# Gated attention and expert layer, two batches per core: the second batch's transposed scores before the first's last quad of sums, and the residual copied into PSUM

### What does this kernel compute?

```python
def proj(x, W, b):
    return (x @ W.T + b).reshape(B, S, H, Dk).transpose(0, 2, 1, 3)       # 16 heads of 8
v, k, q = proj(ctx, Wv, bv), proj(ctx, Wk, bk), proj(layernorm(x), Wq, bq)
scores = jnp.einsum('bhqd,bhkd->bhqk', q, v) / jnp.sqrt(jnp.float32(Dk))
scores = jnp.where(mask == 0, jnp.float32(-1000000000.0), scores)
attn = jax.nn.softmax(scores, axis=-1)
attr_value = jnp.einsum('bhqk,bhkd->bhqd', attn, k)
x = x + tanh(g_xattn) * (attr_value.transpose(0, 2, 1, 3).reshape(B, S, H * Dk) @ Wo.T + bo)
# router: sigmoid(layernorm(x) @ gate.T), best group of 4, top 2 of its experts, weights normed
# experts: relu(layernorm(x) @ up.T) ** 2 @ down.T, weighted; shared expert likewise
x = x + tanh(g_ffn) * (routed + shared)
```

### What does the change do?

The residual is no longer put into PSUM by products with the identity and the centring matrix: ScalarE copies x plus the gated output bias (`xb`) into `nat`, and its centred transpose (`xbT`) into `cT`, and only the 8 router columns still take a product. The key bias is added by VectorE where the keys are placed, which ScalarE did as a plain copy, so the product `bo_ps` goes. The product that made the folded weights shrinks from 136 to 10 columns, and GpSimd makes the centred ones (`wall_c`). In TensorE's queue the second batch's transposed scores and the subtraction of its maximum come before the first batch's last quad of sums; the fourth quad's mask for batch 1 comes from a VectorE copy, not a product. The weights' load grows by 257 columns.

```diff
@@ columns
-    ... ("bq", 1), ("bv", 1), ("bk", 1), ("bo", 1), ("gates", 2), ...
+    ... ("bq", 1), ("bv", 1), ("gates", 2), ...
-WO_COLS, WO_WIDTH = columns((("wo", P), ("woT", P), ("gate", EXPERTS), ("gate_b", EXPERTS)))
+WO_COLS, WO_WIDTH = columns((("wo", P), ("woT", P), ("gate", EXPERTS), ("bo", 1), ("gate_b", EXPERTS),
+                              ("bk_rows", P), ("bo_rows", P)))
@@ PSUM
-        wall_ps = bank(4, 2 * P, NAT)
-        bo_ps = bank(1, 0, 1)
+        wall_ps = bank(4, 2 * P, SIDE)
-            n = (3, 7)[j]
+            n = (3, 2)[j]
@@ gpsimd
+            pool.wait_ge(s_keys, LOCAL)
             only_queries(0)
+            pool.wait_ge(s_bo_rows, 1)
+            pool.wait_ge(s_q_scaled, LOCAL)
+            pool.tensor_tensor(xb[:, :, 0:P], x_mask_sb[:, :, 0:P].bitcast(F32),
+                               bo_rows[:, :].unsqueeze(1).to_broadcast([P, LOCAL, P]), ALU.add).then_inc(s_xb, 1)
             pool.wait_ge(s_max16, 1)
             only_queries(1)
-            pool.wait_ge(s_tanh, 1)
-            pool.wait_ge(s_wo, 16)
-            pool.tensor_scalar(wall[:, 0:P], wo_c("woT"), tanh_g[:, 0:1], None, ALU.mult).then_inc(s_woT, 1)
+            pool.wait_ge(s_gate, 1)
+            pool.tensor_scalar(bo_gated[:, :], neg_bo, tanh_g[:, 0:1], None, ALU.mult).then_inc(s_bo, 1)
             pool.wait_ge(s_bo, 1)
             pool.wait_ge(s_xcT, 2)
-            pool.tensor_scalar(xbT[:, :, :], xcT[:, :, :], bo_all[:, 0:1], None, ALU.add).then_inc(s_xbT, 1)
+            pool.tensor_scalar(xbT[:, :, :], xcT[:, :, :], bo_gated[:, 0:1], None, ALU.subtract).then_inc(s_xbT, 1)
+            pool.tensor_scalar(wall[:, 0:P], wo_c("woT"), tanh_g[:, 0:1], None, ALU.mult).then_inc(s_woT, 1)
+            pool.wait_ge(s_woT, 1)
+            pool.wait_ge(s_wall, 1)
+            pool.tensor_scalar(wall_c[:, :], wall[:, 0:P], wall_mean, None, ALU.add).then_inc(s_wall_c, 1)
@@ scalar
+            def seed_sums(j):
+                act_e.wait_ge(s_xb, 1)
+                act_e.wait_ge(s_probs, GROUPS * (j + 1))
+                act_e.activation(nat_ps(j), xb[:, j, :], ACT.Copy).then_inc(s_nat_seed, 1)
+                act_e.wait_ge(s_xbT, 1)
+                act_e.activation(cT_ps(j), xbT[:, j, :], ACT.Copy).then_inc(s_cT_seed, 1)
...
-            copy_keys(0)
-            copy_keys(1)
+            act_e.activation(bo_rows[:, :], wo_c("bo_rows"), ACT.Copy, scale=tanh_g[:, 0:1]).then_inc(s_bo_rows, 1)
             copy_xcT(1)
             copy_rstd(1)
-            act_e.activation(neg_gate, gate_ps, ACT.Copy, scale=-1.0).then_inc(s_gate, 1)
-            seed_mask_T(0, 0)
+            act_e.activation(side[:, 0:EXPERTS + 1], gate_ps, ACT.Copy, scale=-1.0).then_inc(s_gate, 1)
             act_e.wait_ge(s_wall_ps, 1)
             act_e.activation(wall[:, P:], wall_ps, ACT.Copy, scale=tanh_g[:, 0:1]).then_inc(s_wall, 1)
             add_query_bias(1)
-            seed_mask_T(0, 1)
-            seed_mask_T(0, 2)
+            for g in range(SEEDED):
+                seed_mask_T(0, g)
...
             for g in range(GROUPS):
                 exponentials(0, g)
+            seed_sums(0)
             for g in range(GROUPS):
                 exponentials(1, g)
             router_exp(0)
+            seed_sums(1)
             copy_x1(0)
@@ tensor
-            def residual(j):
-                pe.matmul(nat_ps(j), xbT[:, j, :], frame[:, 0:NAT], start=True, stop=False)
-                pe.matmul(cT_ps(j), centre, xbT[:, j, :], start=True, stop=False)
+            def route_residual(j):
+                pe.wait_ge(s_nat_seed, j + 1)
+                pe.matmul(nat_ps(j, P, EXPERTS), xbT[:, j, :], neg_gate, start=False, stop=False, skip_group_check=True)
 
             def project_out(j):
                 pe.wait_ge(s_attn, j + 1)
-                pe.matmul(nat_ps(j), attnT[:, j, :], wall[:, 0:NAT], start=False, stop=True).then_inc(s_nat, 1)
-                pe.matmul(cT_ps(j), wall[:, NAT:], attnT[:, j, :], start=False, stop=True).then_inc(s_cT_ps, 1)
+                pe.matmul(nat_ps(j), attnT[:, j, :], wall[:, 0:NAT], start=False, stop=True, skip_group_check=True)\
+                    .then_inc(s_nat, 1)
+                pe.wait_ge(s_cT_seed, j + 1)
+                pe.matmul(cT_ps(j), wall_c[:, :], attnT[:, j, :], start=False, stop=True, skip_group_check=True)\
+                    .then_inc(s_cT_ps, 1)
...
             sum_over_keys(0, 0)
+            sum_over_keys(0, 1)
+            pe.wait_ge(s_probs, 3)
             transpose_max(1)
-            pe.wait_ge(s_probs, 2)
-            pe.wait_ge(s_woT, 1)
-            pe.matmul(bo_ps, wall[:, 0:P], first_c("bk"), start=True, stop=True).then_inc(s_bo_ps, 1)
-            sum_over_keys(0, 1)
             sum_over_keys(0, 2)
-            pe.wait_ge(s_maxT[1], 1)
-            put_mask_T(1, SEEDED)
-            sum_over_keys(0, 3)
             pe.wait_ge(s_q_only, 2)
             pe.wait_ge(s_seed, SEEDED + 2)
-            pe.wait_ge(s_seed_dve, 1)
+            pe.wait_ge(s_seed_dve, 2)
             for g in range(GROUPS):
                 second_scores(1, g)
+            pe.wait_ge(s_maxT[1], 1)
             subtract_max(1)
+            sum_over_keys(0, 3)
             pe.wait_ge(s_xbT, 1)
-            residual(0)
+            route_residual(0)
+            pe.wait_ge(s_wall_c, 1)
             project_out(0)
             for g in range(GROUPS):
                 sum_over_keys(1, g)
-            residual(1)
+            route_residual(1)
@@ vector
+            for j in range(LOCAL):
+                place_keys(j)
...
             split_max(1)
+            for g in range(2, GROUPS):
+                seed_mask_T(1, g)
             dve.wait_ge(s_maxT_ps, 2)
             dve.tensor_copy(maxT[:, 1, :], maxT_ps(1)).then_inc(s_maxT[1], 1)
-            dve.tensor_copy(second(1, 2).rearrange("p (i q) -> p i q", q=P),
-                            mask_add[:, 1, :].unsqueeze(1).to_broadcast([P, IN_GROUP, P])).then_inc(s_seed_dve, 1)
-            dve.wait_ge(s_bo_ps, 1)
-            dve.wait_ge(s_tanh, 1)
-            dve.scalar_tensor_tensor(bo_all[:, :], first_c("bo"), tanh_g[:, 0:1], bo_ps, ALU.mult, ALU.add).then_inc(s_bo, 1)
             invert(0)
             divide(0)
```

More of the change, by code:

```diff
@@ L42 @@
 NAT = P + EXPERTS
+SIDE = EXPERTS + 2
 ROW = PAD + EXPERTS + PAD + 2
@@ L57 @@
 FIRST_COLS, FIRST_WIDTH = columns((
-    ("ctx", LOCAL * P), ("wv", P), ("bq", 1), ("bv", 1), ("bk", 1), ("bo", 1), ("gates", 2),
+    ("ctx", LOCAL * P), ("wv", P), ("bq", 1), ("bv", 1), ("gates", 2),
     ("head_scale", IN_GROUP), ("head_rows", IN_GROUP), ("pad", 2)))
 QK_COLS, QK_WIDTH = columns((("wq", P), ("wk", P)))
-WO_COLS, WO_WIDTH = columns((("wo", P), ("woT", P), ("gate", EXPERTS), ("gate_b", EXPERTS)))
+WO_COLS, WO_WIDTH = columns((("wo", P), ("woT", P), ("gate", EXPERTS), ("bo", 1), ("gate_b", EXPERTS),
+                              ("bk_rows", P), ("bo_rows", P)))
 def build(nc, x_mask, first_w, qk_w, wo_w, up_w, down_w, out):
@@ L83, in build @@
         zeros = sb("zeros", [P, P])
-        frame = sb("frame", [P, P + NAT])
+        ident = sb("ident", [P, P])
+        centre = sb("centre", [P, P])
+        side = sb("side", [P, SIDE])
         ident16 = sb("ident16", [P, P], BF16)
@@ L109, in build @@
         attnT = sb("attnT", [P, LOCAL, P])
-        wall = sb("wall", [P, P + NAT])
-        bo_all = sb("bo_all", [P, 1])
+        wall = sb("wall", [P, P + SIDE])
+        wall_c = sb("wall_c", [P, P])
+        bo_gated = sb("bo_gated", [P, 1])
+        bo_rows = sb("bo_rows", [P, P])
+        xb = sb("xb", [P, LOCAL, NAT])
         xbT = sb("xbT", [P, LOCAL, P])
@@ L157, in wo_c @@
             return wo_sb[:, WO_COLS[name][0]:WO_COLS[name][1]]
-        ident = frame[:, 0:P]
-        neg_gate = frame[:, P:NAT]
-        centre = frame[:, NAT:NAT + P]
+        neg_gate = side[:, 0:EXPERTS]
+        neg_bo = side[:, EXPERTS:EXPERTS + 1]
+        neg_mean = side[:, EXPERTS + 1:SIDE]
+        wall_mean = wall[:, P + SIDE - 1:P + SIDE]
         k_ps = bank(6, 0, LOCAL * P)
-        gate_ps = bank(4, P, EXPERTS)
-        wall_ps = bank(4, 2 * P, NAT)
-        bo_ps = bank(1, 0, 1)
+        gate_ps = bank(4, P, EXPERTS + 1)
+        wall_ps = bank(4, 2 * P, SIDE)
         xcT_ps = bank(5, 0, P)
@@ L218, in build @@
         s_mask, s_xc = ([sem(f"s_{n}{j}") for j in range(LOCAL)] for n in ("mask", "xc"))
-        (s_gate, s_woT, s_wall_ps, s_wall, s_bo_ps, s_bo, s_xbT) = (
-            sem(f"s_{n}") for n in ("gate", "woT", "wall_ps", "wall", "bo_ps", "bo", "xbT"))
+        (s_gate, s_woT, s_wall_c, s_wall_ps, s_wall, s_bo, s_bo_rows, s_xbT, s_xb, s_zero_xb, s_neg_mean) = (
+            sem(f"s_{n}") for n in ("gate", "woT", "wall_c", "wall_ps", "wall", "bo", "bo_rows", "xbT", "xb", "zero_xb", "neg_mean"))
+        s_nat_seed, s_cT_seed = (sem(f"s_{n}") for n in ("nat_seed", "cT_seed"))
         (s_first, s_max, s_hi, s_max16, s_maxT_ps, s_second, s_probs, s_sums, s_inv, s_attn) = (
@@ L280, in _ @@
             pool.wait_ge(s_zeros, 1)
```

(61 more changed lines are left out.)

### Where does the old version spend its time?

One profiled execution on the slowest core, in us unless ns is written; L12 is line 12 of the kernel. 1 busy time (PEld: TensorE's weight loads), 2 busy tenths in 40 slices (PEclk: granted clock), 3 DMA queues, 4 the chain that ended last, 5 costly groups with the idle time before them and its releaser, 6 DMA issues.

```text
span 34.3 us, 833 instructions; the slowest of 8 cores (33.3 to 34.3 us)
## 1 busy us (share of the span) xinstructions
PE 28.5 (83%) x302; PEld 19.1 (56%) x302; DVE 21.6 (63%) x80; ACT 16.5 (48%) x42; POOL 10.6 (31%) x26
## 2 busy tenths in 40 slices
PE   1999999999999895947999999999980999989000
PEld 1333098885374512325956398979750999668000
DVE  0890298661299859992733917269899799886400
ACT  0096001649088955969800089740569449800000
POOL 3500026499600049400055000730008950281000
PEclk9999999999999999999999999999999999999998
DMA  0028960079800000000000000000000000000220
GB/s 0 0 51 270 369 166 5 0 176 402 337 4 0 0 0 0 0 19 0 0 0 0 0 0 0 19 0 10 0 0 0 0 0 0 0 0 0 77 74 2
DMA packets 1299, 1.70 MB, mean 50 GB/s; under 512 B 144, under 2 KB 1040, under 8 KB 1296
## 3 DMA queue, kind: packets, MB, share of 16 engines
q1 hardware_dynamic: 1008, 1.32, 12.4%
q10 hardware_dynamic: 288, 0.34, 2.7%
HBM read 1.52 MB, written 0.13 MB: 48 GB/s over the span
## 4 chain that ended last, share of the span: by engine, by line
PE 72%; DVE 10%; ACT 7%; issue 3%; DVEq 0%
PE ps L515 10%; PE ps L471 7%; PE ps L439 7%; PE ps L449 6%; PE ps L434 6%; PE ps L476 5%; PE ps L492 4%; PE ps L421 4%; PE ps L508 3%; DVE act_w L711 3%; PE ps L482 3%; PE ps L487 2%; PE ps L444 2%; PE ps L427 2%; ACT probsT L338 2%
## 5 line engine op out<-in xcount | busy, mean ns | idle before, releaser
L639 DVE TENSOR_REDUCE neg_max<-ps 128x4 f32<-128x512 f32 x8 | 5.1, 684 | 1.8 <-PE ps L439 1.8
L338 ACT ACTIVATE probsT<-ps 128x512 f32<-128x512 f32 x8 | 4.1, 604 | 3.0 <-PE ps L456 3.0
L515 PE MATMUL ps<-const-bfloat16-1.0 128*128 128x512 bf16 x8 | 3.6, 625 | 0.8 <-PEq L860 0.8
L471 PE MATMUL ps<-probsT,keys 128*32 128x128 f32 x64 | 3.3, 279 | 0.7 <-ACT probsT L338 0.7
L434 PE MATMUL ps<-ident,mask_add 128*128 128x512 bf16 x8 | 3.2, 425 | 0.1
L356 ACT ACTIVATE relu<-ps 128x512 f32<-128x512 f32 (+1 forms) x4 | 1.9, 489 | 2.8 <-PE ps L492 2.8
L476 PE MATMUL ps<-probsT,ones_pad 128*32 128x128 f32 x64 | 3.2, 273 | 0.0
L492 PE MATMUL ps<-x1cT,up_sb 128*128 128x128 f32 x24 | 3.2, 275 | 0.0
L276 POOL TENSOR_TENSOR q_only<-qT,first_sb 128x512 f32<-128x512 f32 x2 | 2.1, 1039 | 3.3 <-DVE max L650 3.3
L258 POOL TENSOR_TENSOR rstd<-var_eps,power 128x1 f32<-128x1 f32 x2 | 1.1, 570 | 6.3 <-DVE var_eps L666 6.3
L326 ACT ACTIVATE ps<-mask_add 128x512 f32<-128x512 bf16 x5 | 2.9, 597 | 0.3 <-DVE neg_max L639 0.3
(11 more groups left out here) (108 smaller groups left out, 57.6 us busy)
## 6 DMA issues: line engine op xcount, KB each, us to landing
up_sb<-up_w SPq DMA_DIRECT2D x1, 384.0 KB, 3.6
down_sb<-down_w SPq DMA_DIRECT2D x1, 384.0 KB, 4.2
x_mask_sb<-x_mask SPq DMA_DIRECT2D x2, 128.0 KB, 3.6
first_sb<-first_w ACTq DMA_DIRECT2D x1, 200.0 KB, 3.6
wo_sb<-wo_w SPq DMA_DIRECT2D x1, 136.0 KB, 4.0
qk_sb<-qk_w ACTq DMA_DIRECT2D x1, 128.0 KB, 4.1
out<-x SPq DMA_DIRECT2D x2, 64.0 KB, 1.5
```

The lines of the kernel that those rows point to most:

```text
L338: act_e.activation(probsT[:, j, g, :, :].rearrange("p i q -> p (i q)"), second(j, g), ACT.Exp)\
L471: pe.matmul(ps[i * QUAD:(i + 1) * QUAD, at:at + P], keys[:, j, tile:tile + QUAD], probsT[:, j, g, i, :], start=(g == 0), stop=False, tile_ ...
L515: pe.matmul(bank(3), nc.const_aps.tensor(1.0, [P, P], BF16), nc.const_aps.tensor(1.0, [P, BANK], BF16), start=True, stop=True)
L639: dve.tensor_reduce(neg_max[:, j, g * IN_GROUP:(g + 1) * IN_GROUP], first(j, g).rearrange("p (i k) -> p i k", k=P), AX.X, ALU.max, negate= ...
```

### How fast was the old version?

| | us |
|---|---|
| median of 3 runs | 36.24 (36.14 to 36.35) |
| the profiled execution's own time | 36.32 |
| its span on the slowest core | 34.3 (cores 33.3 to 34.3) |
| TensorE busy (matmul) | 28.5 (83%), 302 instructions |
| VectorE busy | 21.6 (63%) |
| ScalarE busy | 16.5 (48%) |
| GpSimd busy | 10.6 (31%) |
| TensorE's part of the chain that ended last | 72% |
| VectorE's and ScalarE's parts of it | 10% and 7% |
| pieces of that chain: `bo_ps` product L576 | 0.17 |
| `residual`, nat and cT (L482, L483), per batch | 0.43 and 0.22 |

### Did it help?

Change in run time: +0.71%.

The changed kernel takes 36.53 us (median of 20 runs, 36.24 to 38.67) against 36.24 us (20 runs, 35.90 to 38.69). The ratio to the kernel before is 1.0071, with a 95% interval of 1.0038 to 1.0104: slower by 0.14 to 0.38 us, small but clear of noise.

A forecast was written before the change was run, and what follows sets the result against it. TensorE's queue was taken to bound the kernel up to 25 us, with a second chain from batch 0's moments setting the end. Terms summed to +0.25 us, taken as +0.15: 36.40 us, range 35.95 to 36.70.

The forecast's parts named there:

- the uncut sum: Whole kernel: the predicted effects add up to +0.25 us, before allowing for a possibly larger gain early on.
- The step that named the queue order: Batch 0's last sums: second scores and subtraction (1.07 + 0.22) pass ahead, so they end near 19.0 instead of 18.51 us.
- small terms: Before batch 0's sums end: bias product, closer packing behind it and an earlier start together save 0.3 to 0.6 us.
- early gain: ScalarE's 0.48 us wait for the maxima's transpose: reordered seeds and the smaller fold save an estimated 0.15 us.
- The tighter packing: TensorE's queue behind the removed bias product: work packs closer, part of the 0.3 to 0.6 us saved; no size of its own.
- The division to the moments: Batch 0: division ends near 20.4 us, TensorE idles about 1 us, and a projection from idle gives moments 0.65 us after division.
- The moments 0.2 to 0.3 later: Batch 0's moments, now at 20.73 us, come near 21.0, later by 0.2 to 0.3 us.
- Everything behind follows: After batch 0's moments: all later work is delayed too, as the second inversion waits for the router scores.
- Batch 1's residual lies in a wait, and the copies and the key bias fall into idle time: TensorE time freed by batch 1's residual already waits for division; ScalarE copies and VectorE key bias fill idle time; no size.
- The early exponentials buy nothing: Batch 1's exponentials start 1.3 us earlier but buy little, since their sums stand behind the first projection.
- TensorE's freed work lies in a wait: TensorE before the projections: about 1 us idle before the first; batch 1's freed residual time already waits for the division.
- The cut from +0.25 to +0.15 us: Whole kernel: forecast lowered from +0.25 to +0.15 us because the early gain may be larger than counted.

### Why was the prediction right, and where a term was mis-sized?

The forecast was slower by about 0.15 us, 36.40 in a range of 35.95 to 36.70, by a sum of 0.25 us. Measured was 36.53 us and a ratio of 1.0071 (1.0038 to 1.0104), which is +0.26 us; of the three outcomes it gave chances to, slower by over 0.5% had the largest (0.38). That the uncut sum meets this is partly luck: the first moments of the new x came 0.42 us later and not 0.2 to 0.3, and the stretch from the first scores to the last VectorE instruction grew by 0.39 us. Where single instants are compared below, they are those of a core of the changed kernel and of the profiled core before whose first scores began at 8.04 and 8.06 us.

**The main cause.** TensorE's queue ran batch 1's transposed scores and the subtraction of its maximum (1.07 + 0.22 us) before batch 0's last quad of sums, and that quad releases the chain which sets the end: inversion, division, projection, moments, router, and only behind the router's scores the inversion of batch 1. With all else of the change kept and that quad put back to its old place, the kernel took 34.96 us (ratio 0.967 to before), and the stretch from the first scores to the last VectorE instruction fell from 24.24 to 22.82 us. With the order alone on the kernel before it took 37.36 us, and that stretch rose from 23.85 to 24.87. So the order costs 1.0 to 1.4 us, the rest saves 0.6 to 1.0, and the change is what is left, +0.39 us in the stretch.

**The step that named the queue order: right, and mis-sized.** The prediction let the sums of batch 0 end near 19.0 us, from 18.51 + 1.29 for what passed ahead, less 0.32 for the mask product, less 0.3 to 0.6 for small terms. They ended at 19.18 us. The small terms were 0.30 (19.48 - 19.18), the lower edge: the bias product of 0.17, an early gain of 0.20 that was estimated at 0.15 (the first exponentials 6.73 us behind the first scores instead of 6.93), and 0.02 for the earlier first scores, less 0.05 by which the three quads ahead took longer and 0.04 by which the last quad did at its new place (0.61 us against 0.57). The tighter packing that was to help make up the 0.3 to 0.6 isn't there.

**The division to the moments: right.** Inversion and division were to take 1.36 us from the end of the sums; they took 1.31 (19.18 to 20.49). A projection from an idle queue was to give its moments 0.65 after the division; it took 0.66 (20.49 to 21.15). TensorE was to stand idle for about 1 us before it, and waited 1.18. In the chain of waits, from the start of the projection to the moments is 0.51 us here (20.64 to 21.15), and 0.27 in the kernel before (20.46 to 20.73), where other products ran straight ahead of it. The Trainium skill, page "TensorE: Matmul & The Clock Gate", section "Step-by-step: what each phase is for", says that a product alone in the pipe cannot hide its drain while a stream can; the trace agrees in direction, 0.51 against 0.27 us. But the 0.27 begins only where the chain lets the product ahead end; counted from its own start in the timeline the projection before took 0.43 us to the moments (20.30 to 20.73), and with the last quad put back, behind the router's product, it took 0.51 as it does here (19.05 to 19.56). So no run here shows how much of the difference is the drain.

**The moments 0.2 to 0.3 later: they came 0.42 later**, 21.15 against 20.73. That is the mis-sized term handed on.

**Everything behind follows: right.** The lateness is 0.39 us at batch 1's division, 0.39 at its moments and 0.39 at the last instruction.

**Batch 1's residual lies in a wait, and the copies and the key bias fall into idle time: consistent, though no run takes them apart.** In the kernel before, TensorE's products ahead of batch 1's projection ended at 24.34 us and the division at 24.32, level with each other; in the changed kernel TensorE waits 0.24 us for the division, and the projection follows the division by 0.06 us as it did by 0.05. ScalarE's copies of batch 0 run from 16.91 to 17.39 us, between its exponentials of the two batches (end 16.81, start 18.59).

**The early exponentials buy nothing: right.** They began 1.24 us earlier (18.59 against 19.83), ended at 20.65, and the sums that read them began behind the projection, which itself began at 20.64.

**TensorE's freed work lies in a wait: right, for batch 0 by a run of its own.** Two products like the removed ones, put back into the wait with their results unused, left the stretch at 24.24 us. In part this is also why the parts don't add up: the order alone costs 1.02 us and the rest alone saves 1.03, yet together they cost 0.39, so 0.40 us of the saving is lost. Of it, 0.26 lies behind the division: with the old order the removed residual stood between division and projection, and without it the moments follow the division by 0.66 us instead of 0.86, while with the new order it had run inside the wait, and without it they follow by 0.66 instead of 0.60. The other 0.14 lies ahead of the inversion: counted from the first scores, the rest of the change lets it start 0.79 us earlier with the old order (9.73 against 10.52) and 0.65 with the new one (11.17 against 11.82). With the old order the mask product stood just ahead of the last quad, and with it gone the quad's values take 0.22 us instead of 0.36; with the new order they take 0.36 either way. The saving that survives, 24.87 - 24.24 = 0.63 us, is near the mask product, the bias product and the early gain together (0.32 + 0.17 + 0.20).

**The cut from +0.25 to +0.15 us: wrong.** It had no row behind it. The time moved by 0.14 to 0.38 us, the stretch by 0.39. Why the median of an execution moved less than the stretch isn't settled; the start of the cores scatters by over a microsecond, and the time is that of the slowest.

**The larger load:** with it alone on the kernel before, the stretch is 23.85 us, unchanged, and the ratio 1.0033 (0.9986 to 1.0080). It is no cause of the longer body; whether it adds a tenth or two to the start stays open.

### What carries over to other kernels?

When a queue is reordered, ask of each passed-over group what it releases: work that starts a long chain on other engines (here a 0.97 us inversion, then a division) belongs ahead of work whose result is first read by something later in the same queue. Here that place is worth 1.42 us. A saving and a reorder shipped in one change can hide each other: this one was +0.7%, its savings alone are -3.3%, and only running each part without the other showed that. Before counting products taken from an engine as a gain, look whether they stood in a wait or would stand in one after the rest of the change.

### What did the runs show of the hardware?

The body of the kernel, from the first scores to the last VectorE instruction, repeats to 0.03 us between the cores of a profile, but for cores that start over 1 us late (24.19 against 24.24 us), and to 0.02 between the profiles of two kernels that differ in the load alone. The start moves by more than 1 us, and only in part with the landing of the first load: over the 16 cores of the two main profiles the first four products that use it start at 3.92 to 4.56 us (5.71 on the core whose load landed at 5.67), but take from 0.60 to 1.23 us, although the granted clock in the rows is 1.00 also where they take longest. Why they differ stays open. Differences of 0.4 us, which medians over 20 runs barely separate, are plain in one profile when counted from a common event. The time of GpSimd's small jobs did not follow the number of tensors read: subtracting a column from 128x256 elements took 0.94 us (13.84 on core 6 of the changed kernel), the sum of two tensors of that size 0.72 us (10.80). On VectorE the inversion of 128x128 took 0.95 us and the product of two such tiles 0.29: the Trainium skill, page "VectorE: DVE Perf Modes", section "First, the fixed hardware budget", says that the reciprocal is an iterated division in hardware, and the factor of 3.3 is in accord with that, though no run here takes the two apart. It is this one instruction that makes the wait behind the last sums so long.
